# A feed-forward product made turned and centred, with the variance of its rows from squares by a matmul

**Trace summary.** One profiled execution on the slowest core, in us unless ns is written; L12 is line 12 of the kernel. 1 busy time (PEld: TensorE's weight loads), 2 busy tenths in 40 slices (PEclk: granted clock), 3 DMA queues, 4 the chain that ended last, 5 costly groups with the idle time before them and its releaser, 6 DMA issues.

```text
span 66.3 us, 1504 instructions; the slowest of 8 cores (65.1 to 66.3 us)
## 1 busy us (share of the span) xinstructions
PE 60.2 (91%) x553; PEld 45.6 (69%) x553; DVE 46.6 (70%) x119; ACT 41.0 (62%) x87; POOL 17.9 (27%) x39
## 2 busy tenths in 40 slices
PE   5999969999999999999999999999987898999800
PEld 2336637667677797886888789889755596978700
DVE  0157864999989597996679939636788648667670
ACT  5302673909959892896929958701968969595010
POOL 4144049999999000720001002000002000003000
PEclk9999999999999999999999999999999999999999
DMA  0788899899899998000000000000000000000001
GB/s 0 206 115 194 267 363 329 295 352 243 145 163 365 339 317 321 22 0 0 0 5 0 0 10 0 0 0 0 0 10 0 0 0 0 0 0 0 0 0 40
DMA packets 2310, 6.79 MB, mean 103 GB/s; under 512 B 256, under 2 KB 768, under 8 KB 2048
## 3 DMA queue, kind: packets, MB, share of 16 engines
q1 hardware_dynamic: 2304, 6.71, 35.5%
HBM read 6.65 MB, written 0.07 MB: 101 GB/s over the span
## 4 chain that ended last, share of the span: by engine, by line
PE 71%; DMA 9%; ACT 6%; DVE 5%; SPq 2%; issue 2%; DVEq 0%; ACTq 0%
PE s_ps L845 10%; DMA wk<-in_all 9%; PE t_ps L898 9%; PE o_ps L783 6%; PE t_ps L818 4%; PE t_ps L872 3%; PE o_ps L872 3%; PE s_ps L909 3%; PE s_ps L898 3%; PE t_ps L783 3%; PE t_ps L819 2%; PE t_ps L821 2%; ACT L465 2%; PE o_ps L1023 2%; PE t_ps L790 2%
## 5 line engine op out<-in xcount | busy, mean ns | idle before, releaser
L403 ACT ACTIVATE prob<-s_ps,negmax 128x512 f32<-128x512 f32 x16 | 11.0, 697 | 1.7 <-DVE negmax L574 1.7
L574 DVE TENSOR_REDUCE negmax<-s_ps 128x1 f32<-128x512 f32 x16 | 10.1, 678 | 0.8 <-PE s_ps L845 0.8
L756 PE MATMUL s_ps<-const-bfloat16-1.0 128*128 128x512 bf16 x17 | 6.6, 529 | 0.8 <-PEq L1111 0.8
L356 POOL COPY rsum<-inverse 128x256 f32<-128x256 f32 x4 | 1.6, 397 | 16.5 <-DVE inverse L580 16.5
L898 PE MATMUL t_ps<-PT,V 128*64 128x128 f32 x96 | 5.9, 276 | 0.0
L898 PEld LDWEIGHTS t_ps<-PT,V 128*64 128x64 f32 x96 | 5.2, 137 | 0.9 <-issue 0.9
L410 ACT COPY PT<-t_ps 128x1024 f32<-128x1024 f32 x3 | 3.0, 1015 | 3.4 <-PE t_ps L872 3.4
L554 DVE TENSOR_TENSOR Klo<-o_ps,Khi 128x512 fp32r<-128x512 f32 x6 | 4.1, 688 | 0.8 <-ACT Khi L394 0.7
L756 PEld LDWEIGHTS s_ps<-const-bfloat16-1.0 128*128 128x128 bf16 x17 | 2.1, 133 | 3.3 <-issue 3.2
L560 DVE COPY V<-t_ps 128x512 f32<-128x512 f32 x6 | 4.0, 688 | 0.2
L394 ACT CAST Khi<-o_ps 128x512 fp32r<-128x512 f32 x6 | 3.6, 597 | 0.5 <-PE o_ps L783 0.4
(11 more groups left out here) (217 smaller groups left out, 155.4 us busy)
## 6 DMA issues: line engine op xcount, KB each, us to landing
context<-in_all SPq DMA_DIRECT2D x1, 1040.0 KB, 9.8
outs<-in_all SPq DMA_DIRECT2D x1, 1024.0 KB, 16.5
cross<-in_all SPq DMA_DIRECT2D x1, 768.0 KB, 11.6
ffn<-in_all SPq DMA_DIRECT2D x1, 768.0 KB, 18.8
wq<-in_all SPq DMA_DIRECT2D x2, 256.0 KB, 5.8
wk<-in_all SPq DMA_DIRECT2D x2, 256.0 KB, 6.4
wv<-in_all SPq DMA_DIRECT2D x2, 256.0 KB, 6.5
fw<-in_all SPq DMA_DIRECT2D x1, 512.0 KB, 17.5
```

What stands on the lines that cost most here:

```text
L403: nc.scalar.activation(prob[:, head % 8, :], s_ps[bank], ACT.Exp, bias=negmax[:, head:head + 1], accum_out=psumr[:, head:head + 1]).then_i ...
L574: nc.vector.tensor_reduce(negmax[:, head:head + 1], s_ps[2 * (p % 2) + h], AX_X, ALU.max, negate=True).then_inc(maxed, 1)
L756: mm(bank[:, :], ones[:, 0:P], ones, start=True, stop=True)
```

**Starting point.**

| | us |
|---|---|
| median of two runs (68.94 to 69.15) | 69.05 |
| the profiled execution's own time | 68.07 |
| its span, slowest core (all cores 65.1 to 66.3) | 66.3 |
| PE busy, share of the span | 60.2, 91% |
| DVE busy | 46.6, 70% |
| ACT busy | 41.0, 62% |
| POOL busy | 17.9, 27% |
| chain that ended last | PE 71%, DMA 9%, ACT 6%, DVE 5% |

**Task.**

```python
x  = x + xcond(layernorm(x), cond, ctx)
# the end of xcond:  h3 = adaln(x, t, norm3_w, norm3_b)
#                    a, gate = split(h3 @ w1 + b1);  x = (a * gelu(gate)) @ w2 + b2 + x
t  = layernorm(x)                                # (x - m) / sqrt(v + eps)
eo = relu(t @ e_w1[0] + e_b1[0]) @ e_w2[0] + e_b2[0]
z  = t + eo
x  = x + (z - mean(z)) * rsqrt(var(z) + eps) * gamma + beta
```

**Patch.** x1 less its row mean is now made turned: each row of the feed-forward's second weights is centred by GpSimd (`fw2c`, from row sums that VectorE makes in the last group of self-attention), the residual is centred too (`r2c`), and TensorE adds both in a bank, `x1T_ps`. VectorE copies and squares it; a matmul with a tile of 1/128 gives the variance on all partitions, another its column for the last epsilon. x1 itself is added up in `down_ps` by four matmul pairs, one ahead of the expert and three behind it, and is read there by the last instruction. The bias beta is folded into `xf`, the expert's second bias into `b2w`. The fourth value tile shares a bank with the third. Three matmuls that kept TensorE busy there are gone (`WARM`). Of the diff, declarations of tiles and semaphores are left out.

```diff
@@ -31,7 +31,7 @@
 EPS = 1e-5
 Y_EARLY = 4
 
-WARM = {"inputs": 11, "modulation": 2, "h1": 1, "expert's norm": 2, "expert's row": 1}
+WARM = {"inputs": 11, "modulation": 2, "h1": 1}
 
 
 R_COND, R_NORM, R_FB1, R_EB1 = 0, 1, 7, 15
@@ -124,6 +124,8 @@
         weighted, mod_sum, mod_bias = sb("weighted", P, 4, D), sb("mod_sum", P, 4), sb("mod_bias", P, 2, 2)
         n = sb("n", P, QT, D)
         xn, xnb, xf = sb("xn", P, D), sb("xnb", P, D), sb("xf", P, D)
+        xf0, xfc, fw2c = sb("xf0", P, D), sb("xfc", P, D), sb("fw2c", P, FFC, D)
+        row_sum, row_mean, average = sb("row_sum", P, FFC + 1), sb("row_mean", P, FFC + 1), sb("average", P, P)
 
 
         h1T = sb("h1T", P, S)
@@ -175,9 +177,9 @@
         cv_ps, cvT_ps = s_ps[0][:, 0:2 * P], s_ps[0][:, 2 * P:4 * P]
 
         gate_ps = [t_ps[1], u_ps, s_ps[0], s_ps[0]]
-        value_ps = [s_ps[2], t_ps[0], s_ps[1], o_ps]
-        down_ps = s_ps[3]
-        eup_ps, edown_ps, std_ps = [s_ps[0], s_ps[1], s_ps[2], t_ps[1]], u_ps, o_ps
+        value_ps = [s_ps[2], t_ps[0], s_ps[1], s_ps[1]]
+        down_ps, x1T_ps, var_ps, column_ps = s_ps[3], o_ps[:, 0:P], t_ps[0][:, 0:P], o_ps[:, P:P + 1]
+        eup_ps, edown_ps = [s_ps[0], s_ps[1], s_ps[2], t_ps[1]], u_ps
         ew1c_ps, b2w_ps = o_ps, s_ps[2]
 
 
@@ -233,6 +238,10 @@
         def gate_rows(c):
 
             return gate_ps[c][:, (c == 3) * P:((c == 3) + 1) * P]
+
+        def value_rows(c):
+
+            return value_ps[c][:, (c == 3) * P:((c == 3) + 1) * P]
 
         def by_pair(ps):
 
@@ -347,7 +356,9 @@
                 pool.wait_ge(xn_done, 1)
                 pool.wait_ge(spread_in, 16)
                 nc.gpsimd.tensor_tensor(xnb[:, :], xn[:, :], vector(V_BO1), ALU.add).then_inc(xnb_done, 1)
-                nc.gpsimd.tensor_tensor(xf[:, :], x[0], vector(V_FB2), ALU.add).then_inc(xf_done, 1)
+                nc.gpsimd.tensor_tensor(xf0[:, :], x[0], vector(V_FB2), ALU.add).then_inc(xf0_done, 1)
+                pool.wait_ge(xf0_done, 1)
+                nc.gpsimd.tensor_tensor(xf[:, :], xf0[:, :], vector(V_BETA), ALU.add).then_inc(xf_done, 1)
 
             for g in range(GROUPS):
                 pool.wait_ge(inverted, g + 1)
@@ -362,13 +373,22 @@
                                             ALU.mult).then_inc(cond_weighted, 1)
 
 
+            nc.gpsimd.memset(average[:, :], 1.0 / P).then_inc(average_set, 1)
+            nc.gpsimd.memset(eps_squared[:, :], EPS * EPS).then_inc(average_set, 1)
+            nc.gpsimd.tensor_scalar(eb2_part[:, :], vector(V_EB2), 1.0 / P, None, ALU.mult).then_inc(eb2_part_done, 1)
+            pool.wait_ge(sums_done, 2)
+            nc.gpsimd.tensor_scalar(row_mean[:, :], row_sum[:, :], 1.0 / D, None, ALU.mult).then_inc(means_done, 1)
+            pool.wait_ge(means_done, 1)
+            nc.gpsimd.tensor_scalar(xfc[:, :], xf0[:, :], row_mean[:, FFC:FFC + 1], None, ALU.subtract).then_inc(xfc_done, 1)
+            for c in range(FFC):
+                nc.gpsimd.tensor_scalar(fw2c[:, c, :], fw2[:, c, :], row_mean[:, c:c + 1], None, ALU.subtract).then_inc(fw2c_done, 1)
+
             pool.wait_ge(inv2_done, 1)
             nc.gpsimd.tensor_tensor(e2[:, heads(0), :], e2[:, heads(0), :], spread_keys(i2, 0), ALU.mult).then_inc(nrm2_done[0], 1)
 
-            pool.wait_ge(aggr_done, N_X1 + 1)
-            nc.gpsimd.tensor_scalar(eps4[:, :], meanvar[:, N_X1, 1:2], EPS, EPS, ALU.add, ALU.mult).then_inc(eps4_done, 1)
-            pool.wait_ge(normed, QT + 3)
-            nc.gpsimd.tensor_tensor(x1b[:, :], x1s[:, :], vector(V_BETA), ALU.add).then_inc(x1b_done, 1)
+            pool.wait_ge(xfc_done, 1)
+            pool.wait_ge(centred_done, 1)
+            nc.gpsimd.tensor_tensor(r2c[:, :], centred[:, 1, :], xfc[:, :], ALU.add).then_inc(r2c_done, 1)
 
         @block.scalar
         def _(act):
@@ -494,11 +514,13 @@
 
 
             load_sqrt(4)
-            root(4, N_X1)
             act.wait_ge(var_spread, 1)
-            nc.scalar.activation(std[:, :], std_ps[:, 0:P], ACT.Sqrt, bias=tiny[:, :]).then_inc(std_done, 1)
+            nc.scalar.activation(std[:, :], var_ps, ACT.Sqrt, bias=tiny[:, :]).then_inc(std_done, 1)
+            act.wait_ge(average_set, 2)
+            act.wait_ge(column_done, 1)
+            nc.scalar.activation(eps4[:, :], column_ps, ACT.Identity, bias=eps_squared[:, :], scale=EPS).then_inc(eps4_done, 1)
             act.wait_ge(eps4_done, 1)
-            root(5, N_Z, eps4)
+            root(4, N_Z, eps4)
 
         @block.vector
         def _(dve):
@@ -642,6 +664,11 @@
                 if g < 3:
                     read_unit(units[2])
                     read_unit(units[3])
+                if g == 3:
+                    dve.wait_ge(ffn_in, 16)
+                    nc.vector.tensor_reduce(row_sum[:, 0:FFC], fw2, AX_X, ALU.add).then_inc(sums_done, 1)
+                    dve.wait_ge(xf0_done, 1)
+                    nc.vector.tensor_reduce(row_sum[:, FFC:FFC + 1], xf0[:, :], AX_X, ALU.add).then_inc(sums_done, 1)
                 read_o(lead - 2, 2)
             invert_sums(3)
             read_upper(PAIRS - 2)
@@ -699,7 +726,9 @@
             dve.wait_ge(xf_done, 1)
             norm_rows(3, N_R2, out2_ps, n3, r2b, xf[:, :], r2b_done)
             dve.wait_ge(b2w_done, 1)
-            nc.vector.tensor_tensor(b2w[:, :], b2w_ps[:, 0:D], spread[:, V_EB2, :], ALU.add).then_inc(b2w_read, 1)
+            dve.wait_ge(eb2_part_done, 1)
+            nc.vector.scalar_tensor_tensor(out=b2w[:, :], in0=b2w_ps[:, 0:D], scalar=1.0 / P, in1=eb2_part[:, :],
+                                           op0=ALU.mult, op1=ALU.add).then_inc(b2w_read, 1)
             dve.wait_ge(turned, 4)
             modulate(h3T[:, :], t_ps[0][:, P:2 * P], 2, h3_done)
 
@@ -708,22 +737,16 @@
 
 
             for c in range(FFC):
-                dve.wait_ge(value_done, c + 1)
+                dve.wait_ge(value_done, FFC if c >= 2 else c + 1)
                 dve.wait_ge(gelu_done, c + 1)
-                nc.vector.scalar_tensor_tensor(out=hid[:, c, :], in0=value_ps[c][:, 0:P],
+                nc.vector.scalar_tensor_tensor(out=hid[:, c, :], in0=value_rows(c),
                                                scalar=cols[:, R_FB1 + c:R_FB1 + c + 1], in1=gate[:, c, :],
                                                op0=ALU.add, op1=ALU.mult).then_inc(hid_done, 1)
 
-            dve.wait_ge(ff_done, 1)
-            nc.vector.tensor_copy(x1s[:, :], down_ps[:, 0:D]).then_inc(normed, 1)
-            statistics(N_X1, [down_ps[:, 0:D]])
-            dve.wait_ge(turned, 5)
-            nc.vector.tensor_copy(x1T[:, :], t_ps[0][:, 2 * P:3 * P]).then_inc(x1T_done, 1)
-            dve.wait_ge(normed, QT + 3)
-            dve.wait_ge(root_done, 3)
-            dve.wait_ge(b2w_read, 1)
-            nc.vector.scalar_tensor_tensor(out=zb[:, :], in0=b2w[:, :], scalar=veps[:, N_X1:N_X1 + 1], in1=x1s[:, :],
-                                           op0=ALU.mult, op1=ALU.add).then_inc(zb_done, 1)
+            dve.wait_ge(x1T_made, 1)
+            nc.vector.tensor_copy(x1T[:, :], x1T_ps).then_inc(x1T_done, 1)
+            dve.wait_ge(x1T_done, 1)
+            nc.vector.tensor_tensor(square[:, :], x1T[:, :], x1T[:, :], ALU.mult).then_inc(square_done, 1)
 
             dve.wait_ge(minus_done, 1)
             dve.wait_ge(std_done, 1)
@@ -737,11 +760,11 @@
 
             nc.vector.scalar_tensor_tensor(out=zg[:, :], in0=edown_ps[:, 0:D], scalar=meanvar[:, N_Z, 0:1], in1=spread[:, V_GAMMA, :],
                                            op0=ALU.subtract, op1=ALU.mult).then_inc(zg_done, 1)
-            invert_root(5, N_Z)
+            invert_root(4, N_Z)
             dve.wait_ge(rstd_done, 5)
-            dve.wait_ge(x1b_done, 1)
+            dve.wait_ge(x1_done, 1)
             dve.wait_ge(zg_done, 1)
-            nc.vector.scalar_tensor_tensor(out=result[:, :], in0=zg[:, :], scalar=rstd[:, N_Z:N_Z + 1], in1=x1b[:, :],
+            nc.vector.scalar_tensor_tensor(out=result[:, :], in0=zg[:, :], scalar=rstd[:, N_Z:N_Z + 1], in1=down_ps[:, 0:D],
                                            op0=ALU.mult, op1=ALU.add).then_inc(res_done, 1)
 
         @block.tensor
@@ -1045,26 +1068,37 @@
                 else:
                     if c == FFC - 1:
                         pe.wait_ge(ew1c_read, 1)
-                    mm(value_ps[c][:, 0:P], fw1[:, c * P:(c + 1) * P], h3T[:, :], start=True, stop=True).then_inc(value_done, 1)
+                        pe.wait_ge(r2c_done, 1)
+                        mm(x1T_ps, r2c[:, :], ident[:, :], start=True, stop=False)
+                    mm(value_rows(c), fw1[:, c * P:(c + 1) * P], h3T[:, :], start=True, stop=True).then_inc(value_done, 1)
+            def own_down(c):
+                return mm(down_ps[:, 0:D], hid[:, c, :], fw2[:, c, :], start=False, stop=(c == FFC - 1))
+
+            pe.wait_ge(fw2c_done, FFC)
             for c in range(FFC):
                 pe.wait_ge(hid_done, c + 1)
-                last = mm(down_ps[:, 0:D], hid[:, c, :], fw2[:, c, :], start=False, stop=(c == FFC - 1))
```

(39 more changed lines are left out.)

**After the run.** Change in run time: +1.2%.

The changed kernel takes 68.71 us (median of 11 runs, 68.55 to 69.8). Over the same work the kernel before takes 68.0 us (median of 10, 67.79 to 69.57), less than the first two runs gave. The ratio is 1.012, with a 95% interval of 1.010 to 1.015: slower by about 0.8 us (0.65 to 1.0 by the interval).

A forecast was written before the change was run, and what follows sets the result against it. The prediction took the kernel's end as one dependent chain, each step costing its latency: 0.4 later gated products, 0.2 back at the first ReLU, 0.1 at the last root, +0.3 at most, taken as +0.15: 69.2 us, range 68.6 to 69.8.

The forecast's parts named there:

- The later gated products: Feed-forward: third gated product waits for the value matmul behind the residual; fourth starts near 58.82 instead of 58.42, 0.4 later.
- the price forecast for a pair: Extra residual matmul pair ahead of the fourth value matmul: adds about 0.22, moving the value matmul's end from 58.31 to 58.53.
- The norm's shorter way: Feed-forward's result to first ReLU: 1.5 to 1.65 us instead of 1.75, so 0.1 to 0.25 comes back.
- The last epsilon: Last root's epsilon, from column matmul and ACT step: ready about 0.7 after the expert's product instead of 0.61, 0.1 more.
- The three deferred pairs: Matmul pairs finishing the bank the final add reads: 0.66 plus latency, still hidden.
- GpSimd is idle when it gets the work: GpSimd is idle when it gets the centring; the sum holds no cost for it.
- The forecast's sum: Whole change: 0.4 - 0.2 + 0.1 = +0.3 at most, less if weights load early; +0.15 taken.
- a case of over 1.4 us: New GpSimd work slows VectorE or delays the turned product's start: over 1.4 us, 70.6 us; slower by over 2% has chance 0.03.
- weights loaded ahead of the turned product's last operand: Turned product's weights may load before its last operand, making the loss less than +0.3; +0.15 taken.

**Why the prediction was right in its range and short in its size.**

The forecast was 69.2 us (68.6 to 69.8) against 69.05 before, 0.15 slower and within 2%; measured were 68.71 against 68.0, a ratio of 1.012 (1.010 to 1.015), so slower by 0.8 us. Direction and range held. The size did not: the slowdown is five times the forecast. That the range held is partly luck. The 69.05 came from two runs, and over ten the kernel before has a median of 68.0; taken as ratios, 68.6 to 69.8 against 69.05 reach from 0.993 to 1.011, and the measured 1.012 lies just above. A base 1 us too high made up for a slowdown forecast too small.

**The cause of the outcome.** The change is slower for two reasons of about equal size. Inside the span, the stretch from cross-attention's statistics to the last computing instruction, called the chain here, grew from 10.06 to 10.53 us on every core, mostly because the last two gated products of the feed-forward wait for a value product that stands behind another matmul pair and shares a bank. Outside the span, which reaches from the first to the last instruction, 0.44 us was added: the extra GpSimd instructions moved a fetch of 8 KB of instructions to behind the span, and it goes when the fetch is moved away. Together that is 0.9 us, within the 0.65 to 1.0 us of the ratio's interval.

**The later gated products: right.** The forecast put the last gated product 0.4 later (its own terms, 58.53 and a spacing of 0.26, give 0.37); it was 0.42 later once the delay ahead of it is taken out. Moving only the residual's matmul pair behind the value product brought back 0.22 (10.53 to 10.31), the price forecast for a pair. Giving the fourth value tile its own bank besides brought back 0.29 in all, not 0.4: the gated product was then 0.41 earlier, but its sum in TensorE ended later behind it, by 0.12, with the residual's pair now just ahead of that sum.

**The norm's shorter way: right.** From the feed-forward's result to the first ReLU the forecast had 1.5 to 1.65 us instead of 1.75; it took 1.65. The gain of 0.10 is smaller than the loss ahead of it, as was said.

**The last epsilon: wrong, 0.1.** The forecast let the last root wait 0.1 for the matmul that makes the variance's column and for ScalarE's step behind it. The column's matmul started at 62.98, ahead of the last norm's statistics at 63.18; the epsilon was ready at 63.61, before the row's variance at 63.69. The root started 0.61 behind the statistics, as before. This work stood beside VectorE's two steps, not after them. The three deferred pairs that finish x1 were hidden, as forecast: they ended at 64.03, and the last instruction started at 64.31.

**GpSimd is idle when it gets the work: the first step that failed.** The forecast's sum held nothing for the new GpSimd work, because GpSimd had time. That it could slow VectorE stood only beside the sum, as a case of over 1.4 us; it happened, at a tenth of that. GpSimd's addition of the centred residual ran beside VectorE's n3 (the normalised rows ahead of the feed-forward), which is on the chain, and n3 took 0.43 us instead of 0.29. With the addition moved behind h3T, the feed-forward's modulated input, n3 took 0.28 to 0.29 and the chain 10.38 instead of 10.53. The Trainium skill ("SBUF — State Buffer", section "Who interferes with whom") says that VectorE and GpSimd share one pair of SBUF ports and that a tensor_scalar using both of VectorE's ports is blocked for the whole of a GpSimd instruction that has them. By that rule n3 cannot end ahead of the addition, and the trace agrees: 55.36 behind 55.28. Which ports n3 used no row shows.

**The rest of the sum: what it did not hold.** The sum ended at the last instruction's row, and its +0.3 was then halved for weights loaded ahead of the turned product's last operand. That gain did not come: the copy of the result follows the last gated product's start by 0.92 us in both kernels. Outside the span the changed kernel, and every kernel made from it without the memsets told next, spent 2.18 to 2.31 us where the kernel before spends 1.76 to 1.86. Merging thirteen semaphores into three left that at 2.24. Adding ten memsets and a wait to GpSimd moved the fetch into the span and left 1.80. With the fourth value tile's own bank and the later addition as well, runs took 67.68 and 67.76 us against 67.54 to 68.41 of the kernel before: nothing of the slowdown is left that these runs can see. The Trainium skill ("Runtime: NRT & Kernel Launch", section "Instruction fetch mechanics") says that an engine's sequencer fetches blocks of its program by itself, with the cost mostly hidden. Inside the span the trace agrees: the kernel before with ten memsets more has one more fetch there, and its cores' mean span was 65.63 us against 65.62. Behind the span it does not: 0.44 us.

**What stays open.** That the late fetch belongs to GpSimd's program is shown by moving it with GpSimd instructions alone, in two kernels, and by making one more in the kernel before with such instructions. Why it costs 0.44 us there, and which instructions behind the program wait for it, no row shows; the packet itself took 0.36 to 0.55 us, which would fit a wait for it. Whether the early reductions or the missing clock-keeping matmuls cost anything was not run by itself. The mean span of all cores grew by 0.45 us over 23 and 11 runs (two standard errors: 0.05), and the chain alone by 0.47, so what lies ahead of the chain cost some hundredths at most. The granted clock was 1.00 in the chain of both kernels.

**What to carry to other kernels.**

Price a moved matmul by what stands behind it in TensorE's order and in its bank, not by its own 0.22 us, and put a residual where TensorE waits anyway. An idle engine is not free: look at what runs beside it on shared memory. When a small change does not add up, split the time into a stretch whose start and end are rows and the time outside the span. Here the stretch repeated to 0.02 us over the cores of a kernel and the time outside to about 0.06 either way, while whole times scattered by 0.5. And take the base from more than two runs: here they lay 1 us above the later median.

**What the runs showed of the hardware.**

- An instruction fetch that falls behind the last instruction went with 0.44 us more of timed execution (1.80 to 2.24), in every run of six kernels. Ten memsets and a wait on GpSimd moved it into the span and took the 0.44 away; ten memsets and ten waits in the kernel before added such a fetch inside the span at no cost (0.999, 0.995 to 1.002). So a kernel's time outside its span can fall when work is added.
- A 128x128 tensor_scalar of VectorE on SBUF took 0.43 to 0.44 us beside a GpSimd addition of two SBUF tiles and 0.28 to 0.29 without it.
- Ten semaphores more or fewer, each raised and waited for, made no difference that these runs show: 10.06 and 10.53 in the stretch and 1.80 and 2.24 outside it, as without.
